# Rotary query weights in two rounded parts and three products a block, the gated layer's down product in plain float32, and key and value projections moved

## The diff under test

The 32 blocks of the rotary layer's query product (16 pieces, two blocks each) are made of rounded parts, with three products a block. ScalarE makes the high part of a piece, VectorE the low part of 384 columns, GpSimd that of 640; three pieces are split ahead, in the ranked layer, and the turned input is kept in two parts as well. The gated layer's down product becomes one plain float32 matmul a block, and its hidden activations are kept in one part. In the rotary schedule the first half of group 2's query product and the key and value product of group 5 now stand between scores and probabilities of group 0, those of groups 6 and 7 stand in groups 1 and 2, and those of groups 0 to 4 are done ahead of the layer: group 0 in the last group of the attention before, 1 and 2 at its end, 3 and 4 in the ranked layer. The function that makes the three products is there already:

```diff
@@ -147,7 +147,7 @@
...
-SPLIT_LAYERS = (5,)
+SPLIT_LAYERS = (4, 5)
...
@@ -238,22 +238,15 @@
...
             out += splits[:before] + [(step, i)] + splits[before:]
...
-
...
@@ -847,7 +840,7 @@
...
-        schedule += [*queries(1), ("turn_q", 0), ("turn_k", 0), ("use_q", 1), ("scores", 0), ("kv", 1), ("turn_p", 0), ("heads", 0)]
+        schedule += [*queries(1), ("turn_q", 0), ("turn_k", 0), ("use_q", 1), ("scores", 0), ("kv", 1), ("q_first", 2), ("kv_rows", 5), ("turn_p", 0), ("heads", 0)]
...
-        schedule += [("q_first", g + 1)] if g + 1 < G and (rotary or g > 1) else []
+        schedule += [("q_first", g + 1)] if 2 < g + 1 < G else []
...
+        schedule += [("kv_rows", g + 5)] if rotary and g + 5 < G else []
...
-        schedule += [("project", g - 1)] if g + 1 < G else []
+        schedule += [("project", g - 1)] if g + 1 < G else own(("early_group", 0))
...
-            first, last = {"q_first": (0, None), "q": (PIECE, s_q), "kv": (2 * PIECE, s_kv), "project": (3 * PIECE, s_wo)}.get(step, (0, None))
...
+            first, last = {"q_first": (0, None), "q": (PIECE, s_q), "kv": (2 * PIECE, s_kv), "kv_rows": (2 * PIECE, s_kv), "project": (3 * PIECE, s_wo)}.get(step, (0, None))
...
-                m.stream.add(name, P, PIECE, w_d[g][:, first + h * PIECE:first + (h + 1) * PIECE], used, split=False)
-        ph.schedule = schedule
+                m.stream.add(name, P, PIECE, w_d[g][:, first + h * PIECE:first + (h + 1) * PIECE], used, split=rotary and step in ("q_first", "q"),
+                             by_vector=0.375)
+        queries_only = lambda step, g: pieces(step, g) if step in ("q_first", "q") else []
+        ph.schedule = m.stream.with_splits(schedule, queries_only, stop=2 * GROUPS) if rotary else schedule
...
+    early_ps = (s_ps, o_ps, y_ps)
...
-    def early_scalar(act, pair):
-        act.wait_ge(s_kv, base + 2 * pair + 2)
-        act.activation(kv_rows[:, 2 * pair:2 * pair + 2, :], (s_ps, o_ps)[pair][:, :].rearrange("p (g w) -> p g w", g=2), ACT.Copy).then_inc(s_v, 2)
+    def early_scalar(act, first, last):
+        act.wait_ge(s_kv, base + last + 1)
+        src = early_ps[first // 2][:, :].rearrange("p (g w) -> p g w", g=2)
+        act.activation(kv_rows[:, first:last + 1, :], src[:, 0:last + 1 - first, :], ACT.Copy).then_inc(s_v, last + 1 - first)
...
+        def kv_rows_of(g):
+            act.wait_ge(s_kv, base + g + 1)
+            act.activation(kv_rows[:, g, :], kv_ps[:, 0:KV], ACT.Copy).then_inc(s_v, 1)
...
+                              split=lambda k: m.stream.high(act, k),
...
+            for k in range(AHEAD):
+                m.stream.low(ve, "vector", k)
+            keep_low(m, ve, layer, 5)
...
+            if rotary:
+                parts = m.stream.parts(pe, f"{n}_wq{g}_{ks[0] // 2}")
+                return first_products(m, pe, layer, q_ps[g][:, :], ks, parts, D, g == 0 and ks[0] == 0)
...
+            elif g == 1 and rotary:
+                pe.wait_ge(s_v, base + 5)
...
+        def kv_rows_of(g):
+            pe.wait_ge(s_v, base + g)
+            w = m.stream.plain(pe, f"{n}_wkv{g}")
+            for k in range(KT):
+                last = pe.matmul(kv_ps[:, 0:KV], m.ctxT_own[:, k, :], w[:, k * KV:(k + 1) * KV], start=(k == 0), stop=(k == KT - 1))
+            last.then_inc(s_kv, 1)
...
-        after.early_stream(2, 3)
+        after.early_stream(3, 4)
...
+    def gpsimd(pool):
+        for k in range(AHEAD):
+            m.stream.low(pool, "gpsimd", k)
+    ph.gpsimd = gpsimd
...
+        m.stream.high(act, 0)
...
-        after.early_scalar(act, 1)
+        m.stream.high(act, 1)
+        after.early_scalar(act, 2, 3)
+        m.stream.high(act, 2)
+        after.early_scalar(act, 4, 4)
         keep_turned(m, act, 4, 5)
...
-    hTh, hTl = (m.sb(f"f2_hiddenT_{h}", [P, len(blocks), P], F32R) for h in ("high", "low"))
+    hT = m.sb("f2_hiddenT", [P, len(blocks), P])
...
-                        m.stream.add(name, P, len(pair) * D, m.d["f2_down"][:, b * D:(b + len(pair)) * D], used, by_vector=0.625)
+                        m.stream.add(name, P, len(pair) * D, m.d["f2_down"][:, b * D:(b + len(pair)) * D], used, split=False)
...
-        ph.schedule = m.stream.with_splits(schedule, pieces, before=1)
+        ph.schedule = m.stream.with_splits(schedule, lambda step, c: [] if step == "down" else pieces(step, c), before=1)
...
-        def turn(c):
-            ve.wait_ge(s_hT, c + 1)
-            for (low, src), (high, _) in zip(turned_blocks(c, hTl), turned_blocks(c, hTh)):
-                last = ve.tensor_tensor(low, src, high.bitcast(F32), ALU.subtract)
-            last.then_inc(s_hTl, 1)
...
-            pe.wait_ge(s_hTl, c + 1)
+            pe.wait_ge(s_hT, c + 1)
...
-                hi, lo = m.stream.parts(pe, f"f2_down{c}_{h}")
+                w = m.stream.plain(pe, f"f2_down{c}_{h}")
                 for at, (_, rows) in enumerate(pair):
                     b = c * PER + 2 * h + at
                     cols = slice(at * D, (at + 1) * D)
-                    last = split_product(pe, y_ps[:, :], (hTh[0:rows, b, :], hTl[0:rows, b, :]), (hi[0:rows, cols], lo[0:rows, cols]),
-                                         b == 0, b == len(blocks) - 1)
+                    last = pe.matmul(y_ps[:, :], hT[0:rows, b, :], w[0:rows, cols], start=(b == 0), stop=(b == len(blocks) - 1))
...
-        beside_latent.early_stream = lambda: rotary.early_stream(0, 1)
+        beside_latent.early_group_stream = rotary.early_stream
+        beside_latent.early_stream = lambda: rotary.early_stream(1, 2)
...
+        beside_latent.early_group = rotary.early_tensor
+        beside_latent.early_tensor = lambda pe: rotary.early_tensor(pe, 1, 2)
+        beside_latent.early_scalar = lambda act: rotary.early_scalar(act, 0, 1)
...
-                for k in range(AHEAD):
+                for k in range(2 * GROUPS, 2 * GROUPS + AHEAD):
                     m.stream.high(act, k)
```

More of the change, by code:

```diff
@@ L239, in parts, with with_splits @@
         return self.hi[piece.k % SPLIT], self.lo[piece.k % SPLIT]
-    def with_splits(self, schedule, pieces, before=0):
+    def with_splits(self, schedule, pieces, before=0, stop=None):
         out = []
@@ L246, in with_splits @@
             ks = [self.order[self.at[name]].k for name in pieces(step, i)]
-            splits = [("split", k + AHEAD) for k in ks]
+            splits = [("split", k + AHEAD) for k in ks if stop is None or k + AHEAD < stop]
             out += splits[:before] + [(step, i)] + splits[before:]
         return out
[L252 to L256, removed]
 class Memory:
@@ L870, in attention @@
     schedule += [("keys_values", 0), ("ahead", 0), ("project", G - 1)]
-    EARLY = 4
     def pieces(step, g):
-        return {"q_first": [f"{n}_wq{g}_0"], "q": [f"{n}_wq{g}_1"], "kv": [] if rotary and g < EARLY else [f"{n}_wkv{g}"],
+        return {"q_first": [f"{n}_wq{g}_0"], "q": [f"{n}_wq{g}_1"], "kv": [] if rotary else [f"{n}_wkv{g}"], "kv_rows": [f"{n}_wkv{g}"],
                 "project": [f"{n}_wo{g}_0", f"{n}_wo{g}_1"]}.get(step, [])
@@ L882, in stream @@
                 context_stream(g)
-            first, last = {"q_first": (0, None), "q": (PIECE, s_q), "kv": (2 * PIECE, s_kv), "project": (3 * PIECE, s_wo)}.get(step, (0, None))
+            if step == "early_group":
+                beside.early_group_stream(g)
+            first, last = {"q_first": (0, None), "q": (PIECE, s_q), "kv": (2 * PIECE, s_kv), "kv_rows": (2 * PIECE, s_kv), "project": (3 * PIECE, s_wo)}.get(step, (0, None))
             names = pieces(step, g)
@@ L901, in early_tensor @@
             for k in range(KT):
-                last = pe.matmul((s_ps, o_ps)[g // 2][:, at:at + KV], m.ctxT_own[:, k, :], w[:, k * KV:(k + 1) * KV], start=(k == 0), stop=(k == KT - 1))
+                last = pe.matmul(early_ps[g // 2][:, at:at + KV], m.ctxT_own[:, k, :], w[:, k * KV:(k + 1) * KV], start=(k == 0), stop=(k == KT - 1))
             last.then_inc(s_kv, 1)
     ph.early_tensor = early_tensor
-    def early_scalar(act, pair):
-        act.wait_ge(s_kv, base + 2 * pair + 2)
-        act.activation(kv_rows[:, 2 * pair:2 * pair + 2, :], (s_ps, o_ps)[pair][:, :].rearrange("p (g w) -> p g w", g=2), ACT.Copy).then_inc(s_v, 2)
+    def early_scalar(act, first, last):
+        act.wait_ge(s_kv, base + last + 1)
+        src = early_ps[first // 2][:, :].rearrange("p (g w) -> p g w", g=2)
+        act.activation(kv_rows[:, first:last + 1, :], src[:, 0:last + 1 - first, :], ACT.Copy).then_inc(s_v, last + 1 - first)
     ph.early_scalar = early_scalar
@@ L990, in gpsimd @@
         run(ph.schedule, dict(context_squares=context_squares, context_scale=context_scale, use_q=use_q, scores=scores,
+                              split=lambda k: m.stream.low(pool, "gpsimd", k),
                               **beside.steps_gpsimd(pool)))
@@ L1013, in use_q @@
                 act.activation(sq[:, 0:HG, :], q_ps[g][:, :].rearrange("p (h d) -> p h d", h=HG), ACT.Square).then_inc(s_sq, 1)
```

(48 more changed lines are left out.)

## What the kernel has to compute

```python
def _L2_xattn_ref(query, key, value, mask, Wq, Wk, Wv, Wo):
    q = (query @ Wq).reshape(b, t, h, d)
    k = (key @ Wk).reshape(b, t, kv_h, d)
    v = (value @ Wv).reshape(b, t, kv_h, d)
    q = apply_rope(q)
    k = apply_rope(k)
    q = q.reshape(b, t, kv_h, g, d)
    logits = jnp.einsum('btkgd,bTkd->bkgtT', q, k) * ATTN_MULT
    logits = MAX_ATTN_VAL * jnp.tanh(logits / MAX_ATTN_VAL)
    logits = jnp.where(m, logits, -1e+30)
    weights = jax.nn.softmax(logits, axis=-1)
    attn = jnp.einsum('bkgtT,bTkd->btkgd', weights, v)
    return attn.reshape(b, t, h * d) @ Wo

def _L2_ffn_ref(x, W_gate, W_up, W_down):
    up = jnp.einsum('td,fd->tf', xf, W_up)
    gate = jax.nn.silu(jnp.einsum('td,fd->tf', xf, W_gate))
    return jnp.einsum('tf,df->td', gate * up, W_down)

x = x + _L1_ffn_ref(_layernorm(x), ...)      # ranked_linear
x = x + _L2_xattn_ref(_layernorm(x), ctx_4096, ctx_4096, ...)   # attention, rotary
x = x + _L2_ffn_ref(_layernorm(x), ...)      # gated_feedforward
```

## The kernel as it stood

| | before |
|---|---|
| median of 3 runs | 397.17 us (396.42 to 401.37) |
| the profiled execution: its own time | 400.73 us |
| the profiled execution: span of its slowest core | 398.9 us (cores 389.9 to 398.9) |
| TensorE matmul busy | 339.3 us, 85% of the span |
| VectorE, ScalarE, GpSimd busy | 56%, 35%, 26% |
| chain that ended last | TensorE 73%, VectorE 13%, ScalarE 5%, GpSimd 4% |
| rotary attention (first query product to last projection) | about 189 to 286 us |
| gated layer | about 288 to 322 us |

### One profiled run, no edit

One profiled execution on the slowest core, in us unless ns is written; L12 is line 12 of the kernel. 1 busy time (PEld: TensorE's weight loads), 2 busy tenths in 40 slices (PEclk: granted clock), 3 DMA queues, 4 the chain that ended last, 5 costly groups with the idle time before them and its releaser, 6 DMA issues.

```text
span 398.9 us, 5287 instructions; the slowest of 8 cores (389.9 to 398.9 us)
## 1 busy us (share of the span) xinstructions
PE 339.3 (85%) x1733; PEld 223.8 (56%) x1733; DVE 222.0 (56%) x653; ACT 140.6 (35%) x388; POOL 102.2 (26%) x137
## 2 busy tenths in 40 slices
PE   0699999879999998788878899998689744999976
PEld 0588765555565565454444455564367532777764
DVE  5747752456554556245425544552767965358883
ACT  3544204424353234211112212222466502567750
POOL 2312001112110000100221111110447910278780
PEclk9889989999999999999969999999989975589995
DMA  6998956989999967565727877776467000000000
GB/s 205 254 303 120 184 175 191 295 179 246 271 261 263 343 220 204 166 206 174 220 67 192 236 225 237 230 246 207 120 200 272 5 0 0 2 2 2 2 2 26
DMA packets 21610, 67.35 MB, mean 169 GB/s; under 512 B 3002, under 2 KB 3898, under 8 KB 21576
## 3 DMA queue, kind: packets, MB, share of 16 engines
q1 hardware_dynamic: 18864, 60.59, 48.8%
q0 software_dynamic: 1904, 5.51, 9.2%
q10 hardware_dynamic: 808, 0.84, 0.9%
HBM read 72.17 MB, written 0.26 MB: 182 GB/s over the span
## 4 chain that ended last, share of the span: by engine, by line
PE 73%; DVE 13%; ACT 5%; POOL 4%; issue 4%; DMA 1%; DVEq 0%; ACTq 0%
PE bank L1298 13%; PE bank L1192 13%; PE bank L1881 6%; PE bank L1221 5%; PE bank L1261 4%; POOL sb_weights_low L231 4%; PE bank L709 3%; PE bank L1867 3%; PE bank L928 3%; PE bank L1895 3%; PE bank L1286 2%; PE bank L1229 2%; PE bank L1289 2%; PE bank L1275 2%; PE bank L55 1%
## 5 line engine op out<-in xcount | busy, mean ns | idle before, releaser
L1192 PE MATMUL bank<-sb_weights,sb_x_normed_turned 128*128 128x512 f32 x128 | 61.4, 608 | 2.6 <-ACT sb_x_normed_turned L314 1.4
L1298 PE MATMUL bank<-sb_weights,sb_heads 128*128 128x512 f32 x128 | 57.8, 595 | 0.8 <-DVE sb_heads L1179 0.8
L957 POOL TENSOR_TENSOR sb_probs<-sb_probs,sb_a_rtotal 128x256 f32<-128x256 f32 (+1 forms) x16 | 10.8, 677 | 131.5 <-DVE sb_a_rtotal L1170 131.5
L1298 PEld LDWEIGHTS bank<-sb_weights,sb_heads 128*128 128x128 f32 x128 | 23.1, 190 | 24.2 <-issue 23.0
L1192 PEld LDWEIGHTS bank<-sb_weights,sb_x_normed_turned 128*128 128x128 f32 x128 | 22.8, 195 | 21.4 <-issue 17.8
L1034 ACT ACTIVATE sb_qT<-bank 128x512 f32<-128x512 f32 x16 | 9.6, 598 | 66.0 <-PE bank L1229 66.0
L231 POOL TENSOR_TENSOR sb_weights_low<-sb_weights,sb_weights_high 128x384 fp32r<-128x384 f32 (+2 forms) x18 | 27.7, 1562 | 15.3 <-ACT sb_weights_high L223 15.3
L1815 DVE SCALAR_TENSOR_TENSOR sb_f_gate_up<-bank,sb_f_scales,sb_f_gate_up 128x128 f32<-128x128 f32 x56 | 19.4, 347 | 15.5 <-ACT sb_f_gate_up L1760 8.0
L1179 DVE COPY sb_heads<-bank 128x512 f32<-128x512 f32 x16 | 11.1, 691 | 28.9 <-PE bank L1286 19.7
L1881 PE MATMUL bank<-sb_f_x_part,sb_f_w 128*128 128x128 bf16 x336 | 24.8, 239 | 0.0
L1881 PEld LDWEIGHTS bank<-sb_f_x_part,sb_f_w 128*128 128x128 bf16 x336 | 22.6, 108 | 2.5 <-issue 1.9
(11 more groups left out here) (279 smaller groups left out, 696.8 us busy)
## 6 DMA issues: line engine op xcount, KB each, us to landing
sb_weights<-in_a_w SPq DMA_DIRECT2D x88, 512.0 KB, 5.9
sb_f_w<-in_f_w POOLq DMA_DIRECT2D x7, 768.0 KB, 13.6
sb_weights<-in_f_down SPq DMA_DIRECT2D x5, 512.0 KB, 5.3
sb_weights<-in_f_gate SPq DMA_DIRECT2D x4, 512.0 KB, 4.8
sb_weights<-in_f_up SPq DMA_DIRECT2D x4, 512.0 KB, 5.4
sb_weights<-in_c_w SPq DMA_DIRECT2D x2, 512.0 KB, 10.4
sb_weights<-in_r_w SPq DMA_DIRECT2D x2, 512.0 KB, 4.9
sb_a_kv_rows<-in_x SPq DMA_DIRECT2D x3, 256.0 KB, 5.6
```

What stands on the lines that cost most here:

```text
L1192: last = pe.matmul(q_ps[g][:, :], m.xT[:, k, :], w[:, i * D:(i + 1) * D], start=(k == 0), stop=(k == KT - 1))
L1298: last = pe.matmul(y_ps[:, :], o[:, h, :, :].rearrange("p b r -> p (b r)"), w[:, c], start=(g == 0 and h == 0), stop=(g == G - 1 and h == ...
```

## On the chip

Slower: a run takes 1.9% more time than it did.

The changed kernel takes 408.59 us (median of 5 runs, 405.79 to 413.54) against 397.17 us before. The ratio is 1.019, with a 95% interval of 1.012 to 1.026: slower, though the interval leaves open whether by more than 2%. The medians hold all runs, but the ratios leave out those in which the cores of one die or of both ran at a lower clock and took some per cent longer, and on the third chip used this held for every run of the kernel before (median 415.14 us), so the two kernels timed there are compared with each other alone.

What follows compares the result with a forecast made beforehand. TensorE was taken to bound the kernel where the change acts. Terms of -5, -2, -1, -3, +2.5, +1.5 and -0.5 us summed to -7.5 us, with the clock perhaps a little more: 389.0 us, 8 times in 10 between 383.5 and 395.0.

Steps and rivals of the forecast that it cites:

- the splits delay some steps and start in the ranked layer: +1.5 us: Rotary and ranked layers: splits, with 640 columns of a piece on GpSimd ahead of rotation and softmax, cost 1.5 us.
- the other engines and the weight stream have room: Where the change acts: only TensorE bounds the kernel, and other engines and weight loading have room; no size of its own.
- The rival in the prediction: Rotary layer: GpSimd, busy with splits, holds back rotation and probabilities 1.5 us in each of 8 groups; kernel ends at 399 us.
- Query products, -5 us: Rotary layer: three products of rounded parts take 0.70 us a block against 0.86 plain; 32 blocks save 5 us.
- First group, -3 us with the clock: Rotary group 0: moved query and key work fills 2.73 us of idle, -2 us; less slowing of TensorE after it, -1 us.
- Idle time in groups 3 to 6, +2.5 us: Rotary layer: without key products covering the softmax, TensorE waits 1.4 us four times where three were; costs 2.5 us.
- Down product, -3 us: Gated layer: plain float32 takes about 11 blocks at 0.86, 9.4 us, against 12.8 us with the wait; saves 3 us.
- Key product in the attention before, -0.5 us: Attention before the rotary layer: the key product moved beside its softmax saves 0.5 us.
- The clock: Whole kernel: beyond the summed terms, the clock perhaps brings a little more gain, towards 389.0 us.

## Looking back

### Why the prediction was wrong

**The main cause.** The kernel was forecast at 389.0 us and took 408.6 us, against 397.2 us before. Splitting the query weights three pieces ahead put ScalarE's rounding of a piece that was not loaded yet, and GpSimd's and VectorE's subtractions, ahead of the softmax, of the copy of the probabilities and of the rotation. With those splits merely moved behind the copy of the probabilities the kernel took 399.0 us against 408.3 us on the same chip, and its rotary layer 98.7 us against 108.9.

**The step that failed** is the term "the splits delay some steps and start in the ranked layer: +1.5 us", and with it the sentence that the other engines and the weight stream have room. With plain query products in the same new order the rotary layer took 96.6 us, and 108.2 with the splits: 11.5 us more. With plain products the kernel took 0.986 of the one before, with the splits 1.019. In the ranked layer, too, the changed kernel took 2.1 us more than either the one before or the one with plain products. The forecast was that splits and shorter products together save 3.5 us (+1.5 and -5). Mean busy shares of 35% and 26% on ScalarE and GpSimd said nothing of where in a queue a split stands. Three parts of it:

- Load waits. A split inside group 1 needs the ninth piece from there, and the stream has 8 buffers. ScalarE waited 5.46 us, and TensorE then 2.14 and 1.21 us for what stood behind. With two pieces ahead the load waits fell from 10.3 to 0.4 us, the times of groups 1 and 2 from 13.9 and 13.1 to 10.3 and 11.0 us, and the kernel from 1.019 to 0.998 of the one before.
- The start of the layer, up to the first transposes of queries, 11.7 us against 8.3. Splits stand in VectorE's queue between row scales, keys and rotation, and GpSimd's stretch what VectorE does beside them. Neither two pieces ahead (12.9 us), nor low parts on VectorE alone (13.0), nor both (11.9), nor splits moved inside the groups (11.7) mended it; the plain product did (8.3).
- The steady groups. In groups 3 to 5 the half of the query product behind the scores lies beside the softmax, so its saving only lengthens TensorE's wait, and the mask addition went from 0.42 to 1.09 us beside GpSimd. TensorE's idle time before the probabilities' transpose went from 1.06 to 2.06 us, and the group took 11.0 us, where it took 11.1 us before and 10.6 us with plain products in the new order, though the product in it was 0.6 us shorter. The prediction had allowed for 1.4 us of idle time. With the splits behind the copy it is 1.39 us and the group 10.3 us.

**The rival in the prediction** (GpSimd holds back rotation and probabilities by 1.5 us a group, 399 us) had the direction. The largest delays, though, came by ScalarE and a load, in two groups, and giving the whole low part to VectorE left the kernel at 408.6 us, where the one before took 401.3 us on the same chip.

**The ranked layer** took 13.8 us against 11.7. The normalised rows took 1.74 us against 0.49 beside GpSimd's second and third piece, 1.25 us straight on the path; with two pieces ahead that stretch was gone, and the median was 12.5 us. The rest is a slower TensorE on half of the cores: 14.6 us on four of them, with a granted clock of 0.83 of full between 173 and 183 us, and 12.9 on the others, with 1.00. The kernel with plain query products shows the same step, 13.4 against 11.7 us, on three cores.

**Query products, -5 us.** The rate was right: starts 0.23 us apart in the rotary layer too, and 1.47 us for two blocks where plain ones take 1.72. But only the half of a group's product that stands ahead of the scores can shorten the group. With the splits behind the copy a group took 10.3 us against 10.6 with plain products, 0.3 us and not the 0.6 us that the term counted; in the changed kernel the longer wait for the softmax took that too.

**First group, -3 us with the clock.** Right mechanism, a little large: with plain queries in the new order the start of the layer and its groups 0 and 1 took 26.9 us against 29.2 before (8.3, 8.2 and 10.4 against 8.3, 8.7 and 12.2), 2.3 us less. The granted clock between 200 and 210 us was 1.00 there and 0.66 before. In the changed kernel the load waits took it back.

**Idle time in groups 3 to 6, +2.5 us.** The term counts three idle times of 1.06 us before, but there were two; the third, 2.73 us in group 0, was in the first group's term already. Four times 1.4 less two times 1.06 is 3.5 us. In the changed kernel these groups waited 2.06, 2.06, 2.04 and 1.39 us, 7.6 us and not 5.6. With plain products they waited 1.06 us each, and the groups still took 10.6 us against 11.1, as a key product of 1.7 us had left each of them.

**Down product, -3 us.** Right mechanism, a third too large: 10.8 us against 12.8. The sum of 11 blocks at 0.86 us left out the last three transposes and the copy behind them (327.20 to 328.33). The saving came from three waits for GpSimd's low parts that are gone (0.98, 1.90 and 0.69 us); the plain blocks themselves are longer, 0.86 against 0.70 us.

**Key product in the attention before, -0.5 us.** Wrong in sign: that layer took 116.4 us against 115.6, in each kernel with the new order.

**The clock.** It was to bring a little; it cost. On 6 of 8 cores one of the groups 3 to 5 took 12.7 us and not 11.0. In one of them eight records of the projection took 5.30 us against 3.60, and the granted clock from 250 to 260 us was 0.85. All kernels with 2.06 us of idle time before the probabilities' transpose in these groups had one of 12.7 us (the changed one and the one with two ahead); those whose idle time there was 1.4 us or less had none (the one before, and those with plain products, with low parts on VectorE alone, with both edits and with the splits behind the copy). That the idle time brings it on is argued from this, not shown. The last layer, outside the change, took 64.2 us on the slowest core before and 59.6 us on the slowest of the changed kernel, with a lower clock at its start before; in the profiled executions the changed kernel would have come out some 4 us longer without that. As nothing shows that the change brought it about, it is luck as far as known.

### What to carry to other kernels

Work done ahead has a place in an in-order queue. Before adding a prefetching or splitting step, count how many pieces of the stream lie between the step and the piece it touches, compare that with the number of buffers, and put the step behind whatever the next engine waits for. And read a saving on the busiest engine against the chain that ends each group: where a softmax ends it, a shorter product beside it only makes the wait longer.

### What the runs showed of the hardware

A VectorE instruction that begins beside a GpSimd tensor_tensor can last until that one ends, however short it is: 0.22 us for one column became 1.55 us beside a GpSimd subtraction of 640 columns (1.53 us when it began first), and 0.29 us for 128 columns became 1.57 us. VectorE's product of a bank with one table kept its 0.68 us beside GpSimd's 1.92 us. The Trainium skill, GPSIMD Engine Reference, section Specifications, says that GpSimd shares its SBUF interfaces with VectorE, with contention for instructions of VectorE that have two SBUF inputs or run in a two-port mode. The trace agrees: the mask addition, of two SBUF inputs, went from 0.42 to 1.09 us, and the product that reads one of its inputs from a bank was not stretched.

Three products of rounded parts start 0.23 us apart, 0.70 us a block of 512 columns, against 0.86 us in plain float32. That held in the rotary layer as in the gated one.
